# Four gate products moved under the first scans, and the last norm's steps shifted, in a two-layer adaLN kernel on 8 cores

### Which function is being tuned?

```python
h = _layernorm(x) * (1 + ca) + sa
xz = h @ W_in.T
xr, z = jnp.split(xz, 2, axis=-1)          # 512 channels each
xs = silu(conv1d(xr) + conv_b)             # depthwise, 4 taps
dt_r, b_sel, c_sel = jnp.split(xs @ W_x.T, [64, 80], axis=-1)
dt = softplus(dt_r @ W_dt.T + b_dt)
def step(h, inp):                          # 16 states for each channel
    a_bar = exp(dt_t[:, :, None] * a_diag)
    h = a_bar * h + (dt_t * x_t)[:, :, None] * b_t[:, None, :]
    y = einsum('bds,bs->bd', h, c_t) + D * x_t
x = x + ga * ((y * silu(z)) @ W_out.T)
h = _layernorm(x) * (1 + cb) + sb
x = x + gb * butterfly_ffn(h)              # up to 1024, gelu, down to 256
```

### What does the change do?

Half 1's z products move out of the scan's rounds to the place between the last step ahead of the scans and the first transposes. They use two banks (2 and 3) in turn; the first two wait until VectorE has read half 1's D products out of these banks, the other two until the copy before last is done. ScalarE copies each one to SBUF behind one of the four exponentials of round 0. In half 1's scan the norm's first step (VectorE and GpSimd) comes 0.2 round earlier, ScalarE's normalisation 0.1 round later, and the transposes and the up products 0.2 round later.

```diff
--- before.py
+++ after.py
@@ -120,10 +120,10 @@
     TO_SCALE = [qj for qj in ORDER if way(*qj) != "added"]
     MIXED = ((0, 3), (1, 3))
     TILE_ORDER = (0, 1, 3, 2, 4, 5, 6, 7)
-    AT_Z, Z_BANK, AT_BENT = (2.5, 5.5, 8.5, 11.5), 3, (29.0, 29.5, 30.0, 30.5)
+    AT_BENT = (29.0, 29.5, 30.0, 30.5)
     AT_YG = (17.5, 18.2, 18.9)
     AT_YT, AT_OUT = (17.8, 18.5, 19.3, 20.1), (18.9, 19.7, 20.5, 21.3)
-    AT_LN, AT_UP, UP_STEP = 22.4, 24.7, 0.8
+    AT_LN, AT_UP, UP_STEP = 22.2, 24.9, 0.8
 
     Z_BANKS, Z_PLACE, Z_STEP = (2, 3), 90, 4
     XR = R + 2 * S
@@ -997,7 +997,7 @@
 
             def keep_z(i):
                 wait(z_psum, i + 1)
-                z_kept.step(A(z_tiles[i], whole(Z_BANKS[i % 2] if i < TH else Z_BANK), ACT.Copy))
+                z_kept.step(A(z_tiles[i], whole(Z_BANKS[i % 2]), ACT.Copy))
 
             def gates_of_x():
                 for i in range(TH):
@@ -1047,9 +1047,6 @@
             def gates_of_scan():
 
                 for i in range(TH):
-                    yield AT_Z[i] + 0.9
-                    keep_z(TH + i)
-                for i in range(TH):
                     yield AT_BENT[i]
                     if i == 0:
                         wait(yg_ready, TH)
@@ -1061,11 +1058,11 @@
                     yield AT_YT[k] + 0.3
                     turned_gated(k)
                 for i in range(TH):
-                    yield AT_LN + 0.5 + 0.2 * i
+                    yield AT_LN + 0.8 + 0.2 * i
                     wait(ln_ready[3][0], 1)
                     (ln_even, ln_odd)[i % 2][3][0].step(A(normal[3][i], X[:, i], ACT.Identity,
                                                           bias=norm[:, 5, i:i + 1], scale=norm[:, 4, i:i + 1]))
-                yield AT_LN + 1.9
+                yield AT_LN + 2.2
                 norm_turned(3, 0)
                 for f in range(FT):
                     yield AT_UP + UP_STEP * f + 0.6
@@ -1083,6 +1080,8 @@
                     if s == 0:
                         wait(dt_ready[h], d + 1)
                     a_ready.step(A(whole(A_BANKS[n % 2]), dt_t[:, d, half_cols(h)], ACT.Exp, scale=a_neg[:, s:s + 1]))
+                    if q == 0:
+                        keep_z(TH + d)
                     if d == 0 and q >= 2:
                         scale_states(q - 2, 2)
                     if d >= 2 and q:
@@ -1892,8 +1891,10 @@
 
             def gate_of_x(i):
 
-                if i >= 2:
+                if i % TH >= 2:
                     wait(z_kept, i - 1)
+                elif i >= TH:
+                    wait(d_read[1], i - TH + 3)
                 else:
                     wait(w_con_ready, FT // 2)
                 for k in range(CT):
@@ -1948,6 +1949,8 @@
             advance(parts, DONE - 1)
 
 
+            for i in range(TH, NT):
+                gate_of_x(i)
             wait(d_read[0], TH)
 
             def sum_states(q, j):
@@ -1958,12 +1961,10 @@
                 i, bank, m = h * TH + j, SUM_BANKS[h][j], TO_SCALE.index((q, j))
                 if s == 0:
                     if h == 0:
+                        wait(z_kept, NT)
                         wait(dt_ready[1], DTL)
-                        wait(d_read[1], TH)
                     elif j == 3:
                         wait(yg_ready, TILE_ORDER.index(3) + 1)
-                    else:
-                        wait(z_kept, NT)
                     if (h, j) not in MIXED:
                         wait(d_read[h], TH)
                         mm(whole(bank), ident[:, :], y_s[:, i], start=True, stop=False)
@@ -2054,21 +2055,6 @@
                               start=(f == 0), stop=(f == FT - 1))
                 res_psum.step(last)
 
-            def gates_of_scan():
-
-                for i in range(TH):
-                    yield AT_Z[i]
-                    if i == 0:
-                        wait(d_read[1], TH)
-                    wait(z_kept, TH + i)
-                    for k in range(CT):
-                        at = (TH + i) * P
-                        last = mm(whole(Z_BANK), hT[:, k, at:at + P], w_in1[:, k, DI:2 * DI],
-                                  start=(k == 0), stop=(k == CT - 1))
-                        if k == 0:
-                            yield AT_Z[i] + 0.5
-                    z_psum.step(last)
-
             def turns_of_scan():
 
                 for k in range(TH):
@@ -2081,14 +2067,14 @@
                     yield AT_OUT[k]
                     for _ in output(k):
                         yield AT_OUT[k] + 0.25
-                yield AT_LN + 1.4
+                yield AT_LN + 1.8
                 norm_half(3, 0)
                 for f in range(FT):
                     yield AT_UP + UP_STEP * f
                     for _ in up(0, f):
                         yield AT_UP + UP_STEP * f + 0.4
 
-            parts = due([gates_of_scan(), turns_of_scan(), steps_of_scan()])
+            parts = due([turns_of_scan(), steps_of_scan()])
             for q in range(ROUNDS):
                 wait(h_ready, (q + 1) * DTL)
                 for n, j in enumerate(TURNS):
```

### Where does the old version spend its time?

One profiled execution on the slowest core, in us unless ns is written; L12 is line 12 of the kernel. 1 busy time (PEld: TensorE's weight loads), 2 busy tenths in 40 slices (PEclk: granted clock), 3 DMA queues, 4 the chain that ended last, 5 costly groups with the idle time before them and its releaser, 6 DMA issues. The chain is left out here.

```text
span 586.9 us, 9766 instructions; the slowest of 8 cores (581.7 to 586.9 us)
## 1 busy us (share of the span) xinstructions
PE 511.6 (87%) x3814; PEld 328.9 (56%) x3814; DVE 401.1 (68%) x655; ACT 317.9 (54%) x465; POOL 299.7 (51%) x245
## 2 busy tenths in 40 slices
PE   2999898999999999998998598888888578788997
PEld 2955765555555776665443255454456344447846
DVE  3346577989899312447737879999998888894101
ACT  1313113443435768664557668889876677865230
POOL 1000150999999102012024388999997989931200
PEclk9999689999999999999999779999999999999999
DMA  8964574400000000000010212122211211000011
GB/s 212 255 220 128 178 214 167 150 4 2 3 2 2 4 2 2 2 2 0 3 37 0 56 37 54 49 43 55 54 36 37 37 36 37 19 0 1 0 37 36
DMA packets 22195, 32.47 MB, mean 55 GB/s; under 512 B 4515, under 2 KB 13219, under 8 KB 22147
## 3 DMA queue, kind: packets, MB, share of 16 engines
q1 hardware_dynamic: 20918, 30.73, 19.5%
q10 hardware_dynamic: 1232, 1.12, 0.6%
HBM read 24.25 MB, written 1.21 MB: 43 GB/s over the span
## 5 line engine op out<-in xcount | busy, mean ns | idle before, releaser
L833 POOL TENSOR_TENSOR arena<-arena 128x1024 f32<-128x1024 f32 x44 | 103.5, 2365 | 15.5 <-DVE arena L1430 14.5
L1019 ACT ACTIVATE arena<-PS 128x1024 f32<-128x1024 f32 x72 | 73.6, 1024 | 68.8 <-PE PS L1738 52.1
L2100 PEld LDWEIGHTS PS<-ident,arena 128*128 128x128 f32 x512 | 59.6, 144 | 82.7 <-issue 34.5
L2100 PE MATMUL PS<-ident,arena 128*128 128x128 f32 x512 | 75.0, 283 | 34.8 <-ACT z_first L1038 19.5
L1302 DVE TENSOR_REDUCE slots<-PS 128x1 f32<-128x512 f32 (+3 forms) x152 | 93.0, 659 | 17.4 <-PE PS L1728 15.5
L1085 ACT ACTIVATE PS<-arena,a_neg 128x512 f32<-128x512 f32 x128 | 87.7, 688 | 12.3 <-DVE arena L1530 10.9
L1530 DVE TENSOR_TENSOR_SCAN arena<-PS,carry,arena 128x512 f32<-128x512 f32 x64 | 79.0, 1270 | 11.6 <-ACT PS L1085 11.6
L1530 DVE TENSOR_TENSOR_SCAN arena<-PS,arena 128x512 f32<-128x512 f32 x64 | 74.0, 1208 | 4.3 <-ACT PS L1085 4.2
L1725 PE MATMUL PS<-arena 96*128 96x512 bf16 (+3 forms) x192 | 58.4, 341 | 6.0 <-DVE slots L1302 2.2
L1738 PE MATMUL PS<-arena 99*128 99x128 bf16 x576 | 55.4, 219 | 0.0
L833 POOL TENSOR_TENSOR arena<-arena,cos 128x1024 f32<-128x1024 f32 x20 | 47.4, 2368 | 10.8 <-DVE arena L1530 10.8
(11 more groups left out here) (245 smaller groups left out, 919.8 us busy)
## 6 DMA issues: line engine op xcount, KB each, us to landing
arena<-b_d SPq DMA_DIRECT2D x22, 256.0 KB, 3.7
arena<-arena SPq DMA_DIRECT2D x22, 192.0 KB
cos<-b_d SPq DMA_DIRECT2D x10, 256.0 KB, 3.7
arena<-arena SPq DMA_DIRECT2D x22, 64.0 KB
z_first<-in_x SPq DMA_DIRECT2D x2, 512.0 KB, 8.0
arena<-in_WqT SPq DMA_DIRECT2D x1, 1024.0 KB, 11.7
arena<-in_WkT SPq DMA_DIRECT2D x1, 1024.0 KB, 14.2
w_in<-in_WvT SPq DMA_DIRECT2D x1, 1024.0 KB, 17.2
```

The source lines that it names most:

```text
L833: u_ready.step(pool.tensor_tensor(u_r[u % UPAIRS], dtx[:, 2 * p:2 * p + 2, half_cols(h)], bb[q % BRING].unsqueeze(1).broadcast_to([P, 2, H ...
L1019: ins = A(pT[g % P_RING], PS[:, 2 * (g % 2):2 * (g % 2) + 2, :].rearrange("p a n -> p (a n)"), ACT.Exp, scale=SCALE)
L2100: last = tr(PS[:, TURN_BANKS[j % 2], d * P:(d + 1) * P], h_r[q % HROUNDS][:, d, j * P:(j + 1) * P], ident[:, :])
```

### How long did it take before?

| | before |
|---|---|
| time, median of 3 runs | 591.44 us (590.86 to 593.82) |
| profiled execution: its time, and the span of its slowest core | 588.93 us, 586.9 us |
| PE, DVE, ACT, POOL busy over the span | 511.6, 401.1, 317.9, 299.7 us |
| span of the cores | 581.7 to 586.9 us |
| first scan starts, last scan starts | 329.9 us, 522.4 us |

### What was expected?

VectorE's state scans were taken to bound the kernel, with GpSimd's input products capping the gain. Terms: 3.4 - 0.9 + 1.3 = 3.8 us gained, from 591.4 to 587.6 us, range 584.5 to 591.2.

### Did it help?

Faster: a run takes 0.82% less time than it did.

The changed kernel took 589.08 us (median of 20 runs) against 593.2 us for the kernel before, run in turn with it. The ratio is 0.9918, with a 95% interval of 0.9897 to 0.9938: 0.8% faster. Some executions are some per cent longer because cores show a lower granted clock; the ratios here leave these out, and where fewer than two others were left, no ratio is given. On the 591.44 us of the first measurement that is 586.6 us. The profiled execution took 583.39 us, with a span of 581.4 us on its slowest core.

A forecast was written before the change was run, and what follows sets the result against it.

The forecast's parts named there:

- a net 2.5 us from the z products: Half 0's scans: 3.4 us of waits given back by moving the z products, less 0.9 us for ScalarE's copies.
- VectorE's scans bound the kernel, and each of their idle spells moves the end: Where the change acts, scans run one after another; TensorE's closing products come only after the last; no size of its own.
- caps what can be won: In the scans, GpSimd's input products keep nearly VectorE's pace and so limit the gain; no size given.
- The four z products, 1.02 us each, fit into TensorE's idle 6.41 us: First round of scans: about 4 us of z products fill TensorE's idle spell of 6.41 us.
- ScalarE's copies between the first exponentials cost 0.9 us: First round: copies at most 0.69 us each; second scan some 0.7 us late, fourth about 0.9 us.
- The clock stays at 2.4 GHz; the 2.70 us stall of VectorE in front of round 3 and smaller waits come back, 3.4 us in all: Half 0's first rounds: filling TensorE's idle spell keeps its clock up, returning the stall and smaller waits, 3.4 us.
- the rival mechanism: Second round: clock falls with only transposes, 2.70 us stall returns, copies' 0.9 us stays lost; 593 us, no separate chance.
- The norm's shift is worth 1.3 us: Half 1's scan: most of ScalarE's 2.86 us wait for GpSimd's norm goes; other waits take some; 1.3 us counted.
- crowd the last rounds by another 1 us: Last rounds of half 1's scan, within the rival to 593 us: later up products cost another 1 us.

### Why the prediction had the time right and its parts wrong

The kernel became 0.8% faster (ratio 0.9918, interval 0.9897 to 0.9938), and 587.6 us, a ratio of 0.9935, had been forecast. **The main cause is the shift of half 0's last norm and of the up products inside half 1's scan.** With that shift alone the kernel before took 0.9895 of its time (interval 0.985 to 0.9939), and the stretch from round 23 to the last scan fell from 59.34 to 53.88 us, which is all that the changed kernel shows. With the z products moved alone, half 0's scans took 86.97 us, against 86.98 us before. The prediction had it the other way round: a net 2.5 us from the z products and 1.3 us from the norm. That the sum came near is luck: the z products gave about 2.4 us less and the norm about 4.2 us more than forecast, and 1.3 us were lost again behind the last scan on most cores.

1. **"VectorE's scans bound the kernel, and each of their idle spells moves the end": right for the scans, but not all of it reached the end.** The scans took 5.46 us less, and the measured time fell by 4.8 us (0.0082 times 591.44), with an interval of 3.7 to 6.1 us. Behind the last scan 64.5 us passed on all eight cores before, and in the changed kernel on two; on the other six TensorE's clock fell to 0.50 just behind the last scan's start, and 65.8 to 66.0 us passed. The prediction had no term for that. The prediction also held that GpSimd, which makes the scans' inputs, caps what can be won. In half 0 no such cap showed: with ScalarE's copies two or three exponentials later, VectorE waited 0.56 us in all there on six of eight cores, and never for GpSimd.

2. **"The four z products, 1.02 us each, fit into TensorE's idle 6.41 us": wrong size.** The row with 1.02 us says x2, and it was half a product. In the kernel before, the product's two calls were slotted in apart from each other, and each call of 512 columns in f32 stands in the trace as two matmuls. A product is four matmuls; the 16 of them took 7.13 us, more than the idle spell.

3. **"ScalarE's copies between the first exponentials cost 0.9 us": wrong, they cost 3.4 us, and this is the failing step of this part.** Each copy waits for its product, and the next exponential stands behind the copy. So the second scan of round 0 came 1.5 us late, the ones behind it 1.71 us apart instead of 1.2 us, and round 0 took 7.86 us instead of 4.48 us. The loss of 3.4 us is as large as the 3.5 us that rounds 1 to 15 gave back. With the same products and only the copies two or three exponentials later, half 0's scans took 82.58 us instead of 86.89 us, and round 0 4.48 us. That shows that the move itself was worth over 4 us and the place of the copies ate it. TensorE's clock also held longer there, but it explains little of this: where it fell all the same, on two cores, the scans took 83.93 and 84.17 us. The Trainium skill says in "PSUM — Partial Sum Buffer", section "Engine vs sequencer instructions", that ScalarE's queue is strict FIFO; the trace agrees, with a wait of 1.53 us of a copy in front of an exponential whose own input was long there.

4. **"The clock stays at 2.4 GHz; the 2.70 us stall of VectorE in front of round 3 and smaller waits come back, 3.4 us in all": the sum nearly right, the mechanism half wrong.** Rounds 1 to 15 gave back 3.5 us. But the clock held only through the z products and then fell to 0.50 of full speed, 1.2 GHz, while TensorE had only round 0's transposes: 1.09 us busy in the 4 us before, on the slowest core. That was named as the rival mechanism. The fall was shorter than before, under 7 us instead of over 13 us, and the stall shrank from 2.55 us to 1.76 us on the median core. Of the 3.5 us, 0.8 us is this stall. Round 3, which no longer holds a copy of z, is 1.4 us shorter, and round 9, of which the same is true, 0.7 us. The Trainium skill says in "TensorE: Matmul & The Clock Gate", section "What's actually happening", that the gate follows how busy TensorE has been of late; this trace agrees. The price of the fall was small: with six matmul calls more between those transposes, whose results nobody reads, the clock stayed at 1.00, the stall fell from 1.76 us to 0.64 us on the median core, and half 0's scans took 86.29 us instead of 86.89 us. So only half of the stall's 1.1 us came back; a wait of 0.48 us in round 2 is there instead.

5. **"The norm's shift is worth 1.3 us": right mechanism, four times too small.** The sum took one row, a scan 1.81 us late, and discounted it. Two terms were missed.
   - ScalarE's 2.86 us wait for GpSimd stood in the chain of scaling, transposes and exponentials, so round 23 took 8.74 us, about 3 us over its neighbours, with three late scans (1.81, 0.39 and 0.89 us) and not one. With only VectorE's and GpSimd's steps of the norm earlier, GpSimd's by one input product, round 23 took 5.86 us and the stretch from round 23 to the last scan 2.87 us less.
   - The later up products had been taken for a cost ("crowd the last rounds by another 1 us"). They were a gain of 2.7 us (56.47 to 53.78 us with them added). The first of them had stood on TensorE ahead of state transposes while it waited 1.3 us for the normalised tokens; 0.2 round later it stands behind the round's last transposes. Round 25 fell from 7.97 to 5.91 us, rounds 27 to 29 by 2.0 us and round 31 by 0.3 us; rounds 26 and 30 gave 1.0 and 0.6 us back.

What stays open is why the rounds 26 to 31 differ as they do: the places of all the up products moved together, and no run separates the first from the others. Why the clock falls behind the last scan on most cores is open too. It did so on 26 of 40 cores over the five kernels with the later up products and on 4 of 24 over the three others, but core 7 of the changed kernel did the same work there at 1.00. And no ratio stands behind the z products alone; their verdict rests on the scans' start times in the trace, on eight cores, and on one run whose median core took 584.65 us, against 584.67 us before.

### What carries over to other kernels?

- When small work is slotted into a loop that hands a value from engine to engine, ask of each slot what it waits for and what stands behind it in the same queue. A slot that waits holds up all that stands behind it in its queue, and a fifth of a round was worth 2.7 us here.
- Put a copy where its product is done by the time the queue comes to it: the same four copies, two or three exponentials later, were worth 4.3 us here.
- Price a whole length of the loop (the round's 8.74 us against a neighbour's 5.65 us), not the one idle time that a row shows, and look at the count of a row (the x2 at its end) and at the code before its time is taken for one product.

### What did the runs show of the hardware?

TensorE's clock fell in the changed kernel although TensorE was at no time idle for more than about 2 us after the z products: what stood before and at the fall were transposes of 1.06 and 1.09 us, with waits of 1.94 and 1.89 us behind them (core 7). With six matmul calls more in the same gaps it held at 1.00 on every core. When it falls differs from core to core: 10.1 to 10.8 us after the core's first scan on seven cores and 12.7 us after it on core 7. So the fall also spreads the cores: 86.74 to 87.91 us for half 0's scans with it, 86.28 to 86.30 us without.

The clock can also fall on some cores and not on others for the same work. Behind the last scan the order and the waits are the same on cores 0 and 7 of the changed kernel, 1.71 us idle and then eight transposes, but these ran at 0.50 on core 0 and took 1.97 us, and at 1.00 on core 7 and took 1.09 us. From the last scan to the end that made 65.97 us against 64.50 us.

In f32 each matmul call with 512 columns stands in the trace as two matmuls: the changed kernel's eight calls for the z products are a row of x16, 7.13 us long.
